# Column attention in four PE tiles, and cross attentions whose units, output weights and value projection are reordered by chunk of features

**Profile.** One profiled execution on the slowest core, in us unless ns is written; L12 is line 12 of the kernel. 1 busy time (PEld: TensorE's weight loads), 2 busy tenths in 40 slices (PEclk: granted clock), 3 DMA queues, 4 the chain that ended last, 5 costly groups with the idle time before them and its releaser, 6 DMA issues. The chain is left out here.

```text
span 391.0 us, 6321 instructions; the slowest of 8 cores (386.9 to 391.0 us)
## 1 busy us (share of the span) xinstructions
PE 372.2 (95%) x2592; PEld 290.0 (74%) x2592; DVE 205.3 (53%) x383; ACT 143.4 (37%) x246; POOL 43.1 (11%) x44
## 2 busy tenths in 40 slices
PE   8699999999999999999999989999999999999984
PEld 8589997977565658986667968888887887544552
DVE  0142533567755444278153577766665380755663
ACT  1142332135543524255413144344434633513540
POOL 2000000100000001124210132222202130100000
PEclk9999999999999999999999999999999999999998
DMA  7999996003343577960045999898799810598800
GB/s 190 305 340 316 305 322 230 4 1 109 107 163 91 180 265 215 279 219 2 2 162 169 216 340 274 236 269 264 240 259 244 308 39 0 188 299 266 255 13 27
DMA packets 23531, 75.37 MB, mean 193 GB/s; under 512 B 4416, under 2 KB 4928, under 8 KB 23248
## 3 DMA queue, kind: packets, MB, share of 16 engines
q1 hardware_dynamic: 23360, 74.72, 61.1%
q10 hardware_dynamic: 144, 0.26, 0.3%
HBM read 74.71 MB, written 0.26 MB: 192 GB/s over the span
## 5 line engine op out<-in xcount | busy, mean ns | idle before, releaser
L106 DVE TENSOR_TENSOR w_lo<-w_raw,w_hi 128x1024 fp32r<-128x1024 f32 x45 | 55.5, 1264 | 17.2 <-ACT w_hi L101 17.2
L101 ACT CAST w_hi<-w_raw 128x1024 fp32r<-128x1024 f32 x45 | 45.5, 1045 | 12.2 <-DMA w_raw<-in_weights_dram 11.9
L155 PE MATMUL banks<-w_raw,xT 128*128 128x512 f32 (+2 forms) x96 | 38.8, 553 | 0.1
L338 PE MATMUL banks<-xT,w_raw 128*128 128x128 f32 x256 | 30.3, 276 | 4.0 <-DMA w_raw<-in_weights_dram 3.7
L338 PEld LDWEIGHTS banks<-xT,w_raw 128*128 128x128 f32 x256 | 29.7, 192 | 5.2 <-DMA w_raw<-in_weights_dram 4.1
L162 PEld LDWEIGHTS banks<-still 128*128 128x128 f32 x234 | 30.0, 207 | 4.2 <-issue 3.0
L162 PE MATMUL banks<-still 128*128 128x128 f32 x234 | 31.4, 293 | 1.1 <-DVE still L534 1.1
L1051 PE MATMUL banks<-xT,w_raw 128*128 128x128 f32 x256 | 30.7, 278 | 1.4 <-DVE l1a_by_sin L1184 1.4
L155 PEld LDWEIGHTS banks<-w_raw,xT 128*128 128x128 f32 x96 | 17.3, 190 | 18.6 <-issue 17.5
L1051 PEld LDWEIGHTS banks<-xT,w_raw 128*128 128x128 f32 x256 | 29.3, 192 | 2.0 <-DVE l1a_by_sin L1184 1.5
L404 PE MATMUL banks<-l0a_u,w_raw 128*128 128x512 f32 x64 | 28.6, 592 | 0.0
(11 more groups left out here) (209 smaller groups left out, 660.1 us busy)
## 6 DMA issues: line engine op xcount, KB each, us to landing
w_raw<-in_weights_dram SPq DMA_DIRECT2D x128, 512.0 KB, 7.4
f_b<-in_f_b_dram SPq DMA_DIRECT2D x2, 1152.0 KB, 14.3
l0a_xkT<-in_xkT_dram SPq DMA_DIRECT2D x4, 512.0 KB, 13.2
w_raw<-in_weights_dram SPq DMA_DIRECT2D x3, 256.0 KB, 10.1
x_bo<-in_x_bo_dram SPq DMA_DIRECT2D x2, 256.0 KB, 8.2
xT<-in_xqT_dram ACTq DMA_DIRECT2D x1, 256.0 KB, 7.0
x<-in_x_rows_dram SPq DMA_DIRECT2D x1, 256.0 KB, 14.8
ctx_raw<-in_ctxT_dram SPq DMA_DIRECT2D x1, 256.0 KB, 14.1
```

The lines of the kernel that those rows point to most:

```text
L101: self.nc.scalar.copy(self.w_hi[:, m % SPLIT_SLOTS, 0:w], self.raw[:, n % RAW_SLOTS, 0:w]).then_inc(self.hi_done, 1)
L106: dve.tensor_tensor(self.w_lo[:, m % SPLIT_SLOTS, 0:w], self.raw[:, n % RAW_SLOTS, 0:w], self.w_hi[:, m % SPLIT_SLOTS, 0:w].bitcast(F32), ...
L155: mm = pe.matmul(out, x[:, k, :], self.stream.columns(blocks[k // per_block], col, col + n), start=start and k == 0, stop=stop and k == KC ...
L338: mm = pe.matmul(bank[:, g % 2, h * P:(h + 1) * P], stream.columns(n, col, col + HD), core.xT[:, k, :], start=k == 0 and h == 0, stop=k == ...
```

**Starting point.**

- the profiled execution: 393.36 us, span 391.0 us on its slowest core (cores: 386.9 to 391.0 us)
- granted TensorE clock of the cores: 0.992 to 0.998 of full speed
- PE busy, weight loads busy: 372.2 us (95%), 290.0 us (74%)
- VectorE, ScalarE, GpSimd busy: 205.3 us (53%), 143.4 us (37%), 43.1 us (11%)
- matmuls on zeros (L162): 234 records, 31.4 us
- column attention, first scores to last average (PE): 64.03 to 101.53 us
- cross attention of layer 0, keys to output (PE): 152.29 to 196.29 us
- cross attention of layer 1, turn of x to output (PE): 304.91 to 331.41 us

**Task.**

```python
# x, ctx: (16, 64, 512)
# layer 0 attention: the 64 places are its batch, the 16 batches its sequence
q, k, v = split(x @ Wqkv.T); s = where(causal, q k^T / sqrt(128), min)
x = layernorm(x + softmax(s) v @ Wproj.T)
# layer 0 cross attention: 16 heads x 4 components, 8 features each
q, k, v = [y + 0.1 * amp * einsum('bhsdi,hij->bhsdj', y, interference) for y in (x Wq, ctx Wk, ctx Wv, each + bias)]
w = softmax(einsum('bhqdm,bhkdm->bhqkm', q, k) / sqrt(8), axis=3)
x = layernorm(x + einsum('bhqkm,bhkdm->bhqdm', w, v) @ Wo.T + bo)
x = layernorm(x + low_rank_experts(x))
x = layernorm(x + row_attention(x))            # layer 1, rotary
# layer 1 cross attention: 32 query heads of 16 features, 8 heads of keys and values
x = layernorm(x + attention(x Wq + bq, ctx Wk + bk, ctx Wv + bv) @ Wo + bo)
x = layernorm(x + routed_experts(x))
```

**Change tried.** Column attention: the scores go over the four column tiles in the inner loop; the averages use four row tiles of 32 rows, with the turned probabilities copied in one piece in place of the block-diagonal form, each tile into its own bank, and two sets of four banks in turn from the third average on. Cross attentions: the two units of a step lie on different rows of the array, and steps go through the features chunk by chunk, so a chunk's attended values are copied and its part of the output weights applied when its last unit is done. Two steps' scores have banks in place of four. In layer 0 the projection of the values, their bias (now on ScalarE) and their mixing come behind the first scores, the query's bias and mixing go in two halves, and fewer matmuls on zeros are left. Wq comes before Wv in the stream.

```diff
@@ ColumnAttention @@
-        self.pbd = sb("pbd", [P, JS, 2, P])
+        self.probT = sb("probT", [P, JS, P])
...
+    def average_bank(self, j, i):
+
+        return i if j >= 2 and j % 2 == 0 else 4 + i
...
         def scores(q, j):
             wait(pe, self.masked, q - 1)
-            for i in range(4):
-                pair = QUARTER_PAIRS * q + 4 * j + i
-                for c in range(KC):
+            for c in range(KC):
+                for i in range(4):
+                    pair = QUARTER_PAIRS * q + 4 * j + i
                     mm = pe.matmul(bank[i * PAIR_KEYS:(i + 1) * PAIR_KEYS, q % 2, j * P:(j + 1) * P],
...
         def average(j):
+            pe.wait_ge(self.probT_done, 2 if j < 2 else QUARTERS)
...
-            for c in (2, 3, 0, 1):
-                for r in range(2):
-                    b, rows = 4 + 2 * (c // 2) + r, slice(64 * r, 64 * (r + 1))
...
-                    mm = pe.matmul(bank[:, b, c % 2 * 2 * P:(c % 2 + 1) * 2 * P], stream.columns(self.rows[j // 2], col, col + P)[rows],
-                                   self.pbd[rows, j].rearrange("p i n -> p (i n)"), start=True, stop=True,
-                                   skip_group_check=True, tile_position=(64 * r, 0))
...
+            if j == 2:
+                pe.wait_ge(self.shifted, QUARTERS)
+            else:
+                read = 1 if j == 1 else j - 1
+                wait(pe, self.u_front_done, 2 * read if j > 0 else 0)
+                wait(pe, self.u_back_done, 2 * read if j > 0 else 0)
+            for c in range(KC):
+                for i in range(4):
+                    rows, col = slice(i * PAIR_KEYS, (i + 1) * PAIR_KEYS), j % 2 * DM + c * P
+                    mm = pe.matmul(bank[:, self.average_bank(j, i), c * P:(c + 1) * P],
+                                   stream.columns(self.rows[j // 2], col, col + P)[rows], self.probT[rows, j, :],
+                                   start=c == 0, stop=c == KC - 1, skip_group_check=True, tile_position=(i * PAIR_KEYS, 0))
...
+        turn_scores(3)
+        average(0)
         turn_probs(2)
-        average(0)
-        turn_scores(3)
-        for j in range(1, 4):
-            average(j)
+        average(1)
         turn_probs(3)
-        for j in range(4, JS):
+        for j in range(2, JS):
             average(j)
...
@@ CrossAttention @@
     def unit(self, w, i):
 
-        return w // 2, slice(w // 2 * self.unit_rows, (w // 2 + 1) * self.unit_rows), 2 * (w % 2) + i
+        c, u = divmod(2 * w + i, self.U)
+        return slice(u * self.unit_rows, (u + 1) * self.unit_rows), c
+
+    def completes(self, w):
+
+        return w * 2 // self.U if w >= 0 and (w + 1) * 2 % self.U == 0 else None
...
+    def attended(self, c):
+        return self.core.bank[:, 6 - c % 2, 0:P]
...
         def scores(w):
-
-            wait(pe, self.shifted, self.past + w - 3)
+            wait(pe, self.shifted, self.past + w - 1)
...
-                    mm = pe.matmul(bank[b * SB:(b + 1) * SB, w % 4, i * 4 * SB:(i + 1) * 4 * SB],
+                    mm = pe.matmul(bank[b * SB:(b + 1) * SB, 2 * (w % 2) + i, 0:4 * SB],
...
-        self.project_turned(pe, 2, self.wq, core.xT, norm=norm).then_inc(self.q_done, 1)
+        def output(c):
+            if c is None:
+                return
+            if c == 0:
+                pe.wait_ge(self.x_biased, self.once)
+                core.residual(pe, bank[:, 7, :], True)
+            pe.wait_ge(self.o_done, (self.once - 1) * KC + c + 1)
+            mm = core.project(pe, bank[:, 7, :], self.wo, DM, start=False, source=self.oT, chunks=(c,))
+            if c == KC - 1:
+                mm.then_inc(self.out_done, 1)
+
+        self.project_turned(pe, self.q_bank, self.wq, core.xT, (0, 1), norm)
         if self.mixed:
             self.mix_keys(pe)
-            self.mix_values(pe)
-            pe.wait_ge(self.qT_done, self.once)
-            for c in range(KC):
-                mm = pe.matmul(bank[:, 7, c * P:(c + 1) * P], self.mix[:, c, :], self.QT[:, c, :], start=True, stop=True, skip_group_check=True)
-            mm.then_inc(self.q_mixed, 1)
-        core.busy(pe, 5, 8)
+        self.project_turned(pe, self.q_bank, self.wq, core.xT, (2, 3), norm).then_inc(self.q_done, 1)
+        core.busy(pe, 7, 3)
+        if self.mixed:
+            for h in range(2):
...
+            core.busy(pe, 7, 3)
         pe.wait_ge(self.k_ready, self.once)
-        pe.wait_ge(self.qT_done, self.once)
+        scores(0)
+        scores(1)
         if self.mixed:
-            pe.wait_ge(self.q_ready, 1)
-        for w in range(3):
-            scores(w)
-        for w in range(self.W):
-            if w == 0:
-                core.busy(pe, 5, 6)
-            if w + 3 < self.W:
-                scores(w + 3)
-            if w == 0:
-                core.busy(pe, 5, 10)
-            elif w == 1 and not self.mixed:
-                core.busy(pe, 5, 12)
+            self.project_values(pe, (0, 1))
+        else:
+            core.busy(pe, 7, 16)
+        scores(2)
+        if self.mixed:
+            self.project_values(pe, (2, 3))
+        else:
+            core.busy(pe, 7, 12)
+        turn_probs(0)
+        for w in range(1, self.W):
+            if w + 2 < self.W:
+                scores(w + 2)
+            if w == 1 and self.mixed:
+                self.mix_values(pe)
+            attend(w - 1)
+            output(self.completes(w - 2))
+            if w == 1 and not self.mixed:
+                core.busy(pe, 7, 6)
             turn_probs(w)
-            if w > 0:
-                attend(w - 1)
+        output(self.completes(self.W - 2))
         attend(self.W - 1)
-
-        pe.wait_ge(self.x_biased, self.once)
-        core.residual(pe, bank[:, 7, :], True)
...
-            self.scalar_values(act)
...
+        exponent(0)
+        exponent(1)
+        if self.mixed:
+            act.wait_ge(self.v_done, 1)
+            for c in range(KC):
+                ins = nc.scalar.activation(self.VT[:, c, :], bank[:, 6, c * P:(c + 1) * P], ACT.Identity, bias=self.biases[:, 1, c:c + 1])
+            ins.then_inc(self.vT_done, 1)
         for w in range(self.W):
+            read_attended(w - 1)
             read_probT(w)
-            if w + 3 < self.W:
-                exponent(w + 3)
+            if w + 2 < self.W:
+                exponent(w + 2)
+            if w == 0 and self.mixed:
+                self.scalar_values(act)
+        read_attended(self.W - 1)
...
@@ build @@
                 attn0.tensor(pe)
                 cross0.project_keys(pe)
-                cross0.project_values(pe, range(KC // 2))
                 norm_a0.turn(pe, (0, 1))
-                cross0.project_values(pe, range(KC // 2, KC))
-                norm_a0.turn(pe, (2, 3))
                 cross0.tensor(pe, norm_a0)
...
                 norm_a0.rows(dve)
+                cross0.vector_context(dve)
                 norm_a0.back(dve)
-                cross0.vector_context(dve)
                 cross0.vector(dve)
```

More of the change, by code:

```diff
@@ L301, in __init__ @@
             self.wq[g] = [first, block(BLOCK, (self.q_done, g + 1))]
-        self.rows = [block(BLOCK, (self.averaged[5], 2 * (i + 1))) for i in range(JS // 2)]
+        self.rows = [block(BLOCK, (self.averaged[3], 2 * (i + 1))) for i in range(JS // 2)]
         self.wv, self.wo = [], {}
@@ L399, in values @@
                 stream.ready(pe, self.wv[g // 2])
+            if g == 0:
+                pe.wait_ge(self.u_back_done, 2 * JS)
+                pe.wait_ge(self.u_front_done, 2 * JS)
             for n, k in enumerate((2, 3, 0, 1)):
-                if g == 0 and k % 2 == 0:
-                    pe.wait_ge(self.u_back_done if k == 2 else self.u_front_done, 2 * JS)
                 col = g % 2 * DM + k * P
@@ L453, in tensor, with turned_probs, averages @@
             output(g)
[L455 to L463, removed]
+    def turned_probs(self, q):
+        return self.probT[:, 2 * q:2 * q + 2, :], self.core.bank[:, self.prob_bank(q), 0:2 * P].rearrange("p (j n) -> p j n", j=2)
+    def averages(self, j, i):
+        to = self.u[:, :, :, 16 * j + 4 * i:16 * j + 4 * (i + 1)]
+        return to, self.core.bank[:, self.average_bank(j, i), :].rearrange("p (c n h) -> p c h n", c=KC, h=HEADS)
     def by_row(self, oT, g):
@@ L503, in read_probs @@
             act.wait_ge(self.prob_turned, q + 1)
-            nc.scalar.copy(*self.diagonal(q, 0))
-            nc.scalar.copy(*self.diagonal(q, 1)).then_inc(self.pbd_front_done, 1)
+            nc.scalar.copy(*self.turned_probs(q)).then_inc(self.probT_done, 1)
         def read_averages(j):
[L508 to L513, removed]
+            for i in (0, 1):
+                act.wait_ge(self.averaged[i], j + 1)
+                nc.scalar.copy(*self.averages(j, i)).then_inc(self.u_front_done, 1)
+        exponent(0)
+        for q in range(1, QUARTERS):
             exponent(q)
-            read_probs(q)
+            if q < 3:
+                read_probs(q - 1)
         read_averages(0)
-        exponent(3)
```

(132 more changed lines are left out.)

24 lines of the change are left out of this document (10 added, 14 removed).

**After the run.** The kernel now needs 2.4% less time.

The changed kernel takes 383.15 us (382.54 to 384.41, 4 runs). Against the kernel before, the ratio is 0.9757 with a 95% interval of 0.9716 to 0.9799, so it is faster by about 9.6 us.

The account below looks back on a forecast made before the run. PE's order bounds almost everywhere; cross attentions are bound by serial head, VectorE's work per step and serial tail. Gains of 7.5 us (layer 0), 5.5 (layer 1) and 2 (column attention), 15 off 393.36, give 378.5 us, range 370 to 388.

Parts of the forecast that it names:

- Issue was thought to eat what four tiles give: Column attention: scores already take 68 ns a record and averages double their records, so issue may limit the gain to 2 us.
- VectorE and ScalarE have to drain the banks: Column attention: both engines must still drain every bank, a second reason for taking only 2 us.
- Heads and tails of the cross attentions: Layer 0: head 5 us and tail 4 us shorter; layer 1: scores about 1 us earlier, tail 4.5 us shorter.
- The middle: Layer 0 cross attention's steps: PE's share below VectorE's gains about 1 us; ScalarE's added work and fewer banks lose 2.5 us.
- The strongest way to slower: Cross attention: granted clock falls for 35 to 45 us while ScalarE holds up exponentials, near 405 us; chance of slower 0.03.

**Why the prediction was right in its sum and wrong in its parts.**

The prediction gave 378.5 us with a range of 370 to 388, and the time is 383.15 us. The direction and the range held, but by errors that met: it took 2 us off for the column attention, 7.5 for the cross attention of layer 0 and 5.5 for that of layer 1, 15 in all, and the traces of the slowest cores show 9.9, 0.4 and -0.2. That the sum came out within 5 us is luck.

**The main cause of the gain is the column attention, where PE's tiles are now used in turn.** Its stage, from the first scores to the residual, went from 37.4 to 27.5 us. With the new column attention alone the kernel took 382.3 us, 0.9745 of before (0.9686 to 0.9803), as much as the whole change with 0.9757. With the cross attentions alone it took 1.0048 of before (1.0006 to 1.009).

**Issue was thought to eat what four tiles give; it didn't.** The prediction read 68 ns a record for the scores as a pace near what issue allows. It was the pace of eight records in a row in one column tile. With the tiles in the inner loop a record takes 29 ns, and this edit alone brought 0.9886 of before (0.9831 to 0.994), about half of the gain; the other half is the averages', by difference. That is the term that was mis-sized: 2 us forecast, 9.9 measured. The trace of before holds a hint that the reading missed: the scores of layer 1's row attention, whose matmuls of 64 columns write two halves of the partitions in turn, show 128 records in 5.5 us, 43 ns a record. So the prediction's 68 ns was not a floor of issue.

**VectorE and ScalarE have to drain the banks: right.** The prediction named this as the other thing that would eat the gain. In the averages 32 records take 1.17 us, and then PE waits for VectorE's copies, two of 0.65 us for each average. On the core that kept its clock two averages start every 2.68 us, 1.34 each, against 2.09 to 2.17 before. Timeline, PE, of that core of the changed kernel:

```profile
81.25 2.37 PE L397 MATMUL banks<-l0a_probT,w_raw 32*128 32x128 f32 x64 [0.64 <-DVE l0a_u L581]
83.93 2.37 PE L397 MATMUL banks<-l0a_probT,w_raw 32*128 32x128 f32 x64 [0.31 <-DVE l0a_u L581]
86.61 1.10 PE L166 MATMUL banks<-x,ident 128*128 128x512 f32 x2 [0.31 <-DVE l0a_u L581]
```

The Trainium skill, TensorEngine Tiling (Array Packing), section Performance Considerations, says that tiling speeds up TensorE but not the emptying of PSUM (the banks), and that after a fourfold speedup the copies may become the bottleneck. This trace agrees, with 1.34 us for each average and two copies of 0.65 us in it.

**Heads and tails of the cross attentions: the mechanism right, the tail too large.** The head is what stands before the first scores, the tail what stands behind VectorE's last reciprocal; the prediction shortened both, by work moved behind the first scores and by output weights applied chunk by chunk. Layer 0's scores start 4.3 us earlier behind the keys (forecast 5), layer 1's 1.1 us earlier (forecast 1). The tails lose 2.9 and 2.2 us; 4 and 4.5 were forecast. In the new order a step's product stands right behind its turn and waits 0.68 us for ScalarE's copy between them, in the last steps; before, the turn of the next step stood there.

**The middle is the step that failed.** Between head and tail the prediction took for layer 0 a gain of 1 us, because PE's share of a step would fall below VectorE's, and a loss of 2.5 us, for ScalarE's added work and two score banks in place of four; for layer 1 it took nothing. The measured losses are 6.8 and 3.5 us, and they give back the heads and tails. PE's share did fall, from 2.6 to 1.9 us a step at full clock against VectorE's 2.2, but VectorE then waited 8.8 us for scores, where it had waited 2.9. In layer 0 three causes were taken apart. Projecting the values behind the scores makes the first product wait 2.70 us for ScalarE's copies, and behind that idle time the clock falls to 1.2 GHz for 6.8 us: with zeros put into the wait the clock stayed up and the stage, from the keys to the last output weights, fell from 43.48 to 40.66 us, 2.8 us (3.1 in the mean of the cores). PE takes its program in order, so the turn of step 1 and the scores of step 4 stand behind that product: with both ahead of it the stage fell to 39.28 us, 1.4 us more. What was left of that wait moved to ScalarE, whose exponential stands behind 2.5 us of value copies. The 26.8 us against 20.0 are then explained for 4.2 of 6.8 us; the other 2.6 us were not taken apart. In that last kernel VectorE still waits 1.87, 0.96 and 0.36 us for exponentials and 1.36 us for scores.

In layer 1 the matmuls on zeros that keep PE busy did it. With banks for two steps in place of four, the third step's scores can't be made ahead of them: 16 matmuls on zeros, 3.84 us, stood ahead of scores that could start 2.7 us earlier. With 5 in the place of 16, and 9 in the place of the 12 behind those scores, the stage, from the first scores to the last output weights, fell from 21.46 to 18.34 us on all eight cores.

**The strongest way to slower was there, at a tenth of its price.** The prediction feared the lower clock for 35 to 45 us of a cross attention, and a time near 405 us. The clock did fall in that of layer 0, behind a new wait, but for 6.8 us on six cores and 10.2 us on two, and it cost 2.8 us on the slowest core and up to 4.3 us. It fell in the averages of the column attention too, which the prediction did not name. There seven cores had 0.80 and one 1.00 between 75 and 92 us, with the same program. The stage from the first scores to the residual took 27.4 to 27.6 us on the seven, with 6.8 us at 0.50 in it, and 25.7 us on the one, so the clock took back about 1.8 us there.

**What to carry to other kernels.**

Where small matmuls use tiles of the array, put the tiles in the inner loop and the accumulation in the outer one, and read the pace of records from start to start: their mean duration says nothing of it. When a step gets fewer banks or its inputs come later, go through PE's program again in its order: what waits holds up all that is ready behind it, and filler that was sized for the old schedule becomes a delay in the new one. A gain at the head and tail of a pipeline is lost again where the engine that should pace its middle waits; list that engine's waits one by one.

**What the runs showed of the hardware.**

- Four column tiles used in turn, with fp32 matmuls of 128 x 32 on 128 columns, went at 29 ns a record, and eight records in a row in each tile at 64 ns. Four row tiles of 32 rows on 128 columns went at about 34 ns a record (32 in 1.10 us).
- The clock can fall after a wait and not in it: in the changed kernel's slowest core PE idled 2.70 us, ran 1.7 us at full clock, and then 6.8 us at 0.50. On another core of the same run, and on the slowest with the cross attentions alone, the matmuls directly behind the same wait were slow already (1.07 us for 0.64), and the clock was low for 10.2 us. So cores with the same program differ, by 1.6 us in this stage and by 1.8 us in that of the column attention.
- Zeros of 2.62 us in that wait kept the clock at 1.00 on all eight cores from 142 to 184 us.
